# Second norm of a fused attention block: its small steps in later turns, and the last batch's moments on VectorE

## The diff under test

The groups of the second norm get turns of their own: GpSimd does them in turns 6 to 10 (4, 6, 8, 9 and 10 before), and the normalising of outputs follows one turn later, in 7 to 11 (6, 8, 10, 11 and 12 before). The first two groups so come behind the first norm of batch 7, which stands in turn 5. Of the last batch's second norm, VectorE does the moments' arithmetic in seven instructions straight behind `bn_stats`, GpSimd only the power, and VectorE normalises all four tiles; the shift isn't computed. ScalarE normalises all four output tiles of batch 6 (two before). In the first norm of batch 7, ScalarE normalises two tiles and VectorE two, at the end of turn 6 (ScalarE four before).

```diff
+NORM_TURN = (6, 7, 8, 9, 10)
 def dve_tiles(bb):
-    return 1 if bb < B - 2 else 2
+    return 0 if bb == B - 2 else NB if bb == B - 1 else 1
 # sync
-                sp.wait_ge(S["out_ready"], i + 1)
-                sp.wait_ge(S["out_ready_act"], i + 1)
+                if together != (B - 2,):
+                    sp.wait_ge(S["out_ready"], min(i + 1, len(TOGETHER) - 1))
+                if together != (B - 1,):
+                    sp.wait_ge(S["out_ready_act"], i + 1)
 # scalar
-                    for j in range(NB):
+                    for j in range(NB if bb < B - 1 else 2):
                         if normal_step(bb, j) == s:
                             first_normalise(bb, j)
                 for i, together in enumerate(TOGETHER):
-                    if together[-1] == turn - 5:
+                    if NORM_TURN[i] == turn - 1 and together != (B - 1,):
                         outputs(i)
 # vector
+            def normalise(at):
+                return dve.tensor_scalar(z_all[:, at, :], z_all[:, at, :], mean[:, at:at + 1], rstd[:, at:at + 1],
+                                         ALU.subtract, ALU.mult)
+            def link(ins):
+                chain[0] += 1
+                ins.then_inc(S["last_chain"], 1)
+                dve.wait_ge(S["last_chain"], chain[0])
+            def last_moments():
+                at = slice((B - 1) * NB, B * NB)
+                m_even, q_even, m_odd, q_odd = (stats[:, at, a] for a in (1, 2, 4, 5))
+                h, v = half[:, at], var[:, at]
+                dve.wait_ge(S["z2_stats"], NB * B)
+                dve.tensor_tensor(v, q_even, q_odd, ALU.add)
+                link(dve.tensor_tensor(h, m_even, m_odd, ALU.subtract))
+                dve.tensor_scalar(v, v, 1.0 / D, EPS, ALU.mult, ALU.add)
+                link(dve.tensor_scalar(h, h, 0.5, None, ALU.mult))
+                dve.tensor_tensor(mean[:, at], h, m_odd, ALU.add)
+                link(dve.tensor_tensor(h, h, h, ALU.mult))
+                dve.tensor_tensor(v, v, h, ALU.add).then_inc(S["last_var"], 1)
             def outputs(i):
-                dve.wait_ge(S["norm_ready"], i + 1)
+                if TOGETHER[i] == (B - 1,):
+                    dve.wait_ge(S["last_rstd"], 1)
+                else:
+                    dve.wait_ge(S["norm_ready"], i + 1)
...
                                 mix_stats(turn - 2)
+                                last_moments()
...
+                if s == normal_step(B - 1, 0):
+                    dve.wait_ge(S["x1_shift"], B)
+                    for j in range(2, NB):
+                        normalise((B - 1) * NB + j).then_inc(S["x1_ready"], 1)
                 for i, together in enumerate(TOGETHER):
-                    if together[-1] == turn - 5:
+                    if NORM_TURN[i] == turn - 1 and together != (B - 2,):
                         outputs(i)
 # gpsimd
+            def last_power():
+                at = slice((B - 1) * NB, B * NB)
+                wait(S["last_var"], 1)
+                pool.tensor_tensor(rstd[:, at], var[:, at], power[:, at], ALU.pow).then_inc(S["last_rstd"], 1)
                 for i, together in enumerate(TOGETHER):
-                    if together[-1] == turn - 3:
-                        second_norm(i)
+                    if NORM_TURN[i] == turn:
+                        if together == (B - 1,):
+                            last_power()
+                        else:
+                            second_norm(i)
```

More of the change, by code:

```diff
@@ L165, in attention_block @@
             "norm_chain norm_ready x1_shift x1_ready x1_ps x1t_ready scaled wv_ready "
-            "mix_r mix_k fk_ps r_ps relu_done sq_done gate_ready fv_ps gated_done z2_ready "
+            "mix_r mix_k fk_ps r_ps relu_done sq_done gate_ready fv_ps gated_done z2_ready last_chain last_var last_rstd "
             "z2_stats out_ready out_ready_act stored").split()}
@@ L763, in mix_stats @@
                     dve.bn_stats(stats[:, n * NB + j, :], z_all[:, n * NB + j, :]).then_inc(S["z2_stats"], 1)
+            def normalise(at):
+                return dve.tensor_scalar(z_all[:, at, :], z_all[:, at, :], mean[:, at:at + 1], rstd[:, at:at + 1],
+                                         ALU.subtract, ALU.mult)
+            chain = [0]
+            def link(ins):
[14 more added lines that the diff above has]
+                dve.tensor_tensor(v, v, h, ALU.add).then_inc(S["last_var"], 1)
             def outputs(i):
-                dve.wait_ge(S["norm_ready"], i + 1)
+                if TOGETHER[i] == (B - 1,):
+                    dve.wait_ge(S["last_rstd"], 1)
+                else:
+                    dve.wait_ge(S["norm_ready"], i + 1)
                 for n in TOGETHER[i]:
                     for j in range(dve_tiles(n)):
-                        at = n * NB + j
-                        last = dve.tensor_scalar(z_all[:, at, :], z_all[:, at, :], mean[:, at:at + 1],
-                                                 rstd[:, at:at + 1], ALU.subtract, ALU.mult)
+                        last = normalise(n * NB + j)
                 last.then_inc(S["out_ready"], 1)
```

## The program it belongs to

```python
x = L0_attn_x                                       # (8, 512, 128), f32
x = _layernorm(x + attn(x, W_qkv, W_out))           # 16 heads of 8, rope, causal softmax
x = _layernorm(x + ffn(x, W_r, W_k, W_v, mu_r, mu_k))

def ffn(x, ...):
    x_prev = x shifted by one token
    xr = mu_r * x + (1 - mu_r) * x_prev             # xk the same with mu_k
    r = sigmoid(xr @ W_r.T)
    return r * (square(relu(xk @ W_k.T)) @ W_v.T)
def _layernorm(x, eps=1e-05):
    return (x - mean) / sqrt(var + eps)             # over the last axis, no weights
```

## Baseline

| | us |
|---|---|
| time, median of 3 | 368.98 (368.89 to 370.46) |
| profiled execution: its own time | 368.4 |
| its span in the trace | 366.7 |
| TensorE busy | 317.1 (86%) |
| VectorE busy | 307.8 (84%) |
| ScalarE busy | 241.0 (66%) |
| GpSimd busy | 175.8 (48%) |

### One profiled run, no edit

The page is one execution under the profiler, slowest core; times in us unless marked ns, Lnnn a source line. Parts: engine busy times, 40 slices in busy tenths (PEclk is TensorE's granted clock), DMA queues, the critical chain, the costliest instruction groups (busy, mean ns, idle before and its releaser), DMA issues.

```text
span 366.7 us, 8288 instructions
## 1 busy us (share of the span) xinstructions
PE 317.1 (86%) x2832; PEld 182.9 (50%) x2832; DVE 307.8 (84%) x529; ACT 241.0 (66%) x468; POOL 175.8 (48%) x386
## 2 busy tenths in 40 slices
PE   5969767889999999999999999999999988997620
PEld 2534434644555555555545555555555544575520
DVE  2787889888899999899999989999999953589671
ACT  2333320557786777778778778787887878787862
POOL 8654630243334455446445445544644533518564
PEclk9998995589999999999999999999999999999885
DMA  5399985023432333322242233233224110000213
GB/s 153 146 274 352 298 295 188 4 72 87 109 90 61 90 97 81 80 74 73 73 108 75 63 88 94 73 86 79 71 72 104 26 32 1 2 1 2 58 57 114
DMA packets 25864, 35.79 MB, mean 98 GB/s; under 512 B 5344, under 2 KB 15328, under 8 KB 25824
## 3 DMA queue, kind: packets, MB, share of 16 engines
q1 hardware_dynamic: 25824, 35.28, 34.1%
HBM read 22.15 MB, written 12.58 MB: 95 GB/s over the span
## 4 chain that ended last, share of the span: by engine, by line
PE 42%; DVE 25%; SPq 8%; issue 7%; DMA 6%; ACT 6%; POOL 6%; POOLq 0%; DVEq 0%; ACTq 0%
DVE nmax L678 15%; PE ps_av L437 12%; PE single L399 10%; PE pair L365 7%; DMA xt<-in_x_t 3%; DVE nmax_t L707 3%; PE pair L352 2%; ACT probs L566 2%; SPq L242 2%; PE single L463 2%; SPq L241 2%; PE pair L317 2%; DMA sin<-in_rope_sin 2%; PE single L446 1%; DVE stats L733 1%
## 5 line engine op out<-in xcount | busy, mean ns | idle before, releaser
L566 ACT ACTIVATE probs<-single 128x512 f32<-128x512 f32 x320 | 173.4, 601 | 65.2 <-PE single L399 64.8
L678 DVE TENSOR_REDUCE nmax<-pair 128x8 f32<-128x1024 f32 (+2 forms) x160 | 188.1, 1210 | 11.2 <-PE pair L352 11.2
L923 POOL TENSOR_SCALAR_AFFINE_SELECT probs<-probs 128x512 f32<-128x512 f32 x128 | 79.8, 635 | 120.9 <-ACT probs L566 120.8
L399 PE MATMUL single<-qa,ka 64*128 64x384 f32 (+3 forms) x512 | 88.5, 374 | 3.4 <-DMA qa<-nmax_t 1.6
L437 PE MATMUL ps_av<-probs,vs 128*32 128x512 f32 (+3 forms) x1024 | 89.7, 445 | 0.0
L365 PE MATMUL pair<-ka,qa 62*128 62x512 f32 (+3 forms) x512 | 74.0, 353 | 11.9 <-DVE nmax L678 9.4
L399 PEld LDWEIGHTS single<-qa,ka 64*128 64x128 f32 x512 | 48.5, 191 | 67.6 <-ACT probs L566 57.1
L365 PEld LDWEIGHTS pair<-ka,qa 62*128 62x128 f32 x512 | 47.4, 197 | 19.4 <-DVE nmax L678 12.7
L352 PE MATMUL pair<-of_key,of_query 64*128 64x256 bf16 (+1 forms) x320 | 45.8, 271 | 0.0
L317 PE MATMUL pair<-xt,wqk_t 128*128 128x512 f32 x64 | 32.6, 657 | 10.1 <-DMA xt<-in_x_t 10.1
L537 ACT ACTIVATE split<-rot 128x512 fp32r<-128x512 f32 x16 | 10.1, 630 | 33.1 <-POOL rot L851 33.0
(11 more groups left out here) (63 smaller groups left out, 289.8 us busy)
## 6 DMA issues: line engine op xcount, KB each, us to landing
ka<-k_rows SPq DMA_DIRECT2D x128, 64.0 KB, 2.6
qa<-q_rows SPq DMA_DIRECT2D x128, 64.0 KB, 2.7
q_rows<-split SPq DMA_DIRECT2D x8, 512.0 KB, 4.3
k_rows<-split SPq DMA_DIRECT2D x8, 512.0 KB, 4.2
xt<-in_x_t SPq DMA_DIRECT2D x8, 256.0 KB, 5.2
k_rows<-split SPq DMA_DIRECT2D x8, 256.0 KB, 4.5
z_all<-in_x SPq DMA_DIRECT2D x8, 256.0 KB, 3.0
out<-z_all SPq DMA_DIRECT2D x3, 512.0 KB, 3.2
```

What stands on the lines that cost most here:

```text
L399: return pe.matmul(bank_of("p2", n, t)[:, at:at + T - 128 * j], ka[rows, cc, tok + 128 * j:tok + 128 * j + 128], qa[rows, cc, tok + 128 * ...
L566: act.activation(probs[:, n % 2, t, :], bank_of("p2", n, t)[:, :], ACT.Exp, scale=SCALE).then_inc(S["exp_done"], 1)
L678: return dve.tensor_reduce(dst, src, AX.X, ALU.max, negate=True)
L923: pool.affine_select(out=view, in_=view, compare_op=ALU.is_ge, fill=0.0, base=0, pattern=[[0, view.shape[1]], [1, 128]], channel_multiplie ...
```

## Measured

The kernel needs nearly the same time, 0.49% less.

| | before | after |
|---|---|---|
| median of 20 runs, us | 370.50 (367.49 to 372.39) | 367.99 (366.41 to 370.41) |
| ratio to before, with its 95% interval | | 0.9951 (0.9928 to 0.9974) |
| profiled execution: its own time, us | 368.4 | 368.33 |
| its span, us | 366.7 | 366.6 |
| from the end of batch 7's first moments to the end of the last tile, us | 31.02 | 30.14 |

The kernel is about 0.5% faster by the ratio of the runs, or 1.8 us of 370.5; the two medians by themselves are 2.5 us apart. The point at which the drain, the last 30 us or so, begins is not the same in every execution: in the six profiled here it lies between 332.15 and 334.69 us. So stretches are compared from that point in what follows: the end of VectorE's moments for batch 7's first norm, at 332.89 us before and at 333.23 us after.

The account below looks back on a forecast made before the run. The prediction took GpSimd's chain of small second-norm steps to set the end. Its terms, 2.6 + 0.25 - 0.59 - 0.2, gave about 2.0 us saved: 367.0 us, between 366.0 and 368.3.

Parts of the forecast that it names:

- The new tail: From batch 5's moments to the last tile: 11.7 us in place of 14.29, which is 2.6 us less.
- terms on the mix: Ahead of batch 5's moments: 0.25 us gained by an earlier copy, 0.59 us lost to two VectorE output tiles.
- unlikely case: ScalarE's six output tiles and GpSimd's back-to-back eight-wide norms delay the moments of batches 5 to 7 beyond the tail's gain: 370 us.
- An earlier copy: The copy at 343.84 us, formerly behind six ScalarE output tiles, can start earlier; worth 0.25 us.
- two output tiles ahead of batch 5's moments: VectorE's output tiles of batch 0 and 1 come right ahead of batch 5's moments, costing 0.59 us on the path.
- The moments on VectorE: In batch 7's second norm, steps other than the power run on VectorE while GpSimd has batch 6, off the path.
- The two stores at the end: Stores of batches 6 and 7 follow each other within a microsecond, costing 0.2 us.

## Review

### Why the prediction was half right

The change did two things that pull against each other, and the measured gain of 0.5% is what is left. The main cause of the gain is the last batch's end, where GpSimd computes one power in place of ten steps: from its first step on the norm of batches 4 and 5 to the last tile it is 11.1 us instead of 14.1. The main cause of the gain's being small is that GpSimd comes to that norm 1.5 to 2.2 us later than before. The norm of batches 0 and 1 now stands behind batch 7's first norm, GpSimd works from there without a gap, and VectorE's operations stretch its steps.

With GpSimd's turns of before put back and the rest of the change kept, the kernel took 367.51 us, 0.66% under before (ratio 0.9934, 0.9900 to 0.9969). The changed kernel beside it took 368.81 us (0.9965, 0.9935 to 0.9995); these intervals overlap, so it is the traces that tell the two apart. With the last batch's part left out it took 371.14 us, 0.23% over (ratio 1.0023, 0.9999 to 1.0047). Each row here is one trace, in us after batch 7's first moments.

| kernel | batch 5's moments end | GpSimd starts the norm of 4 and 5 | last tile ends | stretches ahead of batch 5's moments with TensorE's granted clock at 0.50 (1.2 GHz) |
|---|---|---|---|---|
| before | 16.73 | 16.88 | 31.02 | one |
| changed | 16.20 | 19.03 | 30.14 | one |
| changed, a second trace | 17.05 | 18.42 | 29.56 | one |
| GpSimd's turns of before put back | 16.48 | 16.63 | 28.24 | one |
| last batch's part left out | 17.84 | 17.99 | 32.37 | two |
| changed, one input of VectorE's operations from PSUM | 15.89 | 16.04 | 27.06 | none |

With the last batch's part left out the drain was 1.35 us longer than before, but there GpSimd stood ready: the moments came 1.11 us later than before, and TensorE's clock was down twice. So the later turns gain nothing by themselves; that they lose, and whether they bring on the second slow stretch of TensorE, stays open.

- **The new tail: right as a sum, wrong in where it starts.** Forecast was 11.7 us from batch 5's moments to the last tile, in place of 14.29. With GpSimd's turns of before put back it was 11.76 us. In the kernel as changed it was 13.94 us in one execution (349.43 to 363.37) and 12.51 in another. The step that failed is that GpSimd takes up the norm of batches 4 and 5 as soon as batch 5's moments are there; it started 2.83 us behind them (1.37 in the other execution), being still at the norms ahead of it. The forecast had this start 0.34 us later than before, by its terms on the mix; it was 2.15 and 1.54 us later. The prediction knew that the two eight-wide norms were now back to back, and left them to its unlikely case.
- **How long the norms ahead take was not summed.** From the start of batch 7's first norm GpSimd had 16.05 us until batch 5's moments (333.38 to 349.43), and its three norms took 18.88; in the second trace it had 16.89 and they took 18.26. In the kernel before the same three took 17.06 us (328.42 to 345.48), having begun 4.5 us ahead of batch 7's first moments. The forecast's own moments left 16.9 us for them, so that sum alone would have shown no room. Undisturbed they take 13.6 (3.93 + 4.69 + 4.97), which would have fitted. What stretches them is VectorE: while it runs an operation with two inputs from SBUF, GpSimd's step stands still. With the second input of three such operations taken from PSUM, and VectorE just as busy in them, GpSimd's steps fell from 0.54 to 1.11 us back to 0.20 and the gap ahead of batch 5's moments came back (2.30 us). The Trainium skill has this rule ("SBUF — State Buffer", section "Who interferes with whom"): a VectorE instruction with two SBUF inputs contends with a GpSimd instruction that reads SBUF, one with at most one such input does not outside certain modes. The trace agrees: 0.71 us beside a mix with two SBUF inputs, 0.20 beside the gating that reads PSUM.
- **The two small terms on the mix did not matter.** An earlier copy was to give 0.25 us and two output tiles ahead of batch 5's moments to cost 0.59, so that these come 17.07 us after batch 7's first moments instead of 16.73. They came after 16.20 us in one execution and 17.05 in the other: the square that the copy leads to was 0.93 us earlier than before in the first and 0.08 in the second, where TensorE's clock was down at that place, and from the square to the moments it was 0.40 us longer in both, not 0.59. As GpSimd was still busy at that time, they were not on the path.
- **The moments on VectorE are off the path, as forecast.** In the changed kernel the seven small steps run from 355.97 to 356.95 us, and GpSimd comes to the power at 361.19.
- **The two stores at the end cost 0.4 us, not 0.2.** From the last tile to the end of the span it is 2.79 us before, 3.23 and 3.18 in two executions of the changed kernel, and 2.74 where the last batch's part was left out. From issue to landing the last two stores take 2.6 us at the median, the one in the same stretch before 2.3.
- **The total.** Forecast were 367.0 us, 2.0 us or 0.54% under the 368.98 us that three runs of before had given; measured were 367.99 us and a ratio of 0.9951. The prediction held it likelier than not to pass 0.5%; the interval, 0.26 to 0.72%, reaches to both sides of that. That these percentages are near each other is partly chance. In two traces the drain, from batch 7's first moments to the end of the span, was 0.44 and 1.07 us shorter than before (33.81 against 33.37 and 32.74 us), where 2.0 were forecast; in the first, 3.03 us are gained from GpSimd's start on the norm of 4 and 5, 2.15 lost ahead of it and 0.44 behind the last tile. The timed ratio gives 1.8 us, with an interval of 1.0 to 2.7, and beside the experiments 1.3 us (0.2 to 2.4). The gain of 0.44 lies under the first interval and that of 1.07 just inside it, and what the rest is, or whether it is the spread of single executions, stays open. The part of the change that splits batch 7's first norm over two engines was not tried by itself.

### What to carry to other kernels

When work on an engine is put off to let something else go first, add up everything that the engine then has to do up to the next result it waits for, from the rows, and hold it against the time there is: 16 us here for 19 us of steps. An engine's short steps must be priced beside what runs next to them in that stretch; the same GpSimd instruction was 0.20 us beside a VectorE operation that reads PSUM and up to 1.11 us beside ones that read SBUF twice. And where a change has two halves, try each alone, since a small gain can be a larger one less a loss, and read the trace of each half: the kernel without the last batch's part was slower as expected, but not where it was expected.

### What was not expected

- One short GpSimd step can be held through two VectorE operations in a row: 1.11 us, ending at 337.18, under a mix that ended at 336.52 and a sum that ended at 337.12. The record shows no gap between the two, as the sum starts at 336.44. The kernel before had such steps too (1.12 us at 335.72).
- The stretch ahead of batch 5's moments in which TensorE's granted clock is down to 0.50 (1.2 GHz) moves between executions, comes twice in one trace here and not at all in another; what decides it stays open. In the kernel before it is at 342 to 345 us, behind a wait of 2.63 us. In the changed kernel it begins at 337, right after TensorE's wait of 2.22 us for batch 6, and the clock is full again at 341; the same wait of 2.22 us left the clock at 1.00 in the kernel before. The windows of one microsecond show it (width, busy time and instructions of PE, PEld, DVE, ACT, POOL, then PEclk, the share of the DMA engines and GB/s); the kernel before, then the changed one.

```profile
342.00:343.00 1.00, 1.00 (x5) 0.76 (x4) 0.65 (x4) 1.00 (x4) 0.42 (x3) 0.50 0.00 0
```

```profile
338.00:339.00 1.00, 1.00 (x7) 1.00 (x6) 0.31 (x2) 0.91 (x2) 0.70 (x3) 0.50 0.00 0
...
341.00:342.00 1.00, 0.04 (x1) 0.00 (x0) 1.00 (x3) 0.92 (x3) 1.00 (x2) 1.00 0.00 0
```
